# Sorting the first part's tokens for a mixture of experts from one cross step earlier, in smaller pieces

**Profiler page.** One profiled execution on the slowest core, in us unless ns is written; L12 is line 12 of the kernel. 1 busy time (PEld: TensorE's weight loads), 2 busy tenths in 40 slices (PEclk: granted clock), 3 DMA queues, 4 the chain that ended last, 5 costly groups with the idle time before them and its releaser, 6 DMA issues.

```text
span 714.5 us, 25721 instructions
## 1 busy us (share of the span) xinstructions
PE 651.0 (91%) x10344; PEld 553.7 (77%) x10344; DVE 535.3 (75%) x1391; ACT 412.6 (58%) x974; POOL 323.3 (45%) x338
## 2 busy tenths in 40 slices
PE   6999999988999999999999885985989999999992
PEld 3777777777899899999999775974757777778771
DVE  7899999966787788888788886663575444687895
ACT  3677776644666666666666453553555555556651
POOL 4457666426333333322222127674006706743781
PEclk9999999999999999999999997997999999999997
DMA  8322220003100000000000001115002273322222
GB/s 265 85 65 56 58 65 24 4 2 97 41 25 24 17 25 24 10 9 11 10 9 11 11 6 41 39 35 163 17 27 75 82 196 86 85 69 61 63 67 74
DMA packets 52162, 38.10 MB, mean 53 GB/s; under 512 B 4048, under 2 KB 48592, under 8 KB 52048
## 3 DMA queue, kind: packets, MB, share of 16 engines
q1 hardware_dynamic: 47952, 28.07, 13.7%
q0 software_dynamic: 4096, 8.40, 4.0%
HBM read 19.94 MB, written 16.52 MB: 51 GB/s over the span
## 4 chain that ended last, share of the span: by engine, by line
PE 69%; DVE 16%; POOL 6%; issue 4%; ACT 3%; DMA 1%; POOLq 0%; ACTq 0%; DVEq 0%
PE banks L1119 5%; POOL x_sorted L537 5%; PE banks L170 4%; PE banks L962 4%; PE banks L989 4%; PE banks L226 4%; PE banks L963 3%; PE banks L964 3%; PE banks L999 3%; PE banks L147 3%; PE banks L1121 3%; PE banks L1010 3%; PE banks L1120 3%; DVE ff_hidden L1345 2%; PE banks L1140 2%
## 5 line engine op out<-in xcount | busy, mean ns | idle before, releaser
L1608 POOL TENSOR_TENSOR ca_prob<-ca_prob,ca_rsum 128x1024 f32<-128x1024 f32 x32 | 60.9, 1905 | 169.9 <-DVE ca_rsum L1247 169.8
L1345 DVE TENSOR_TENSOR ff_hidden<-ff_gated,banks 128x256 f32<-128x256 f32 x110 | 46.0, 419 | 60.8 <-ACT ff_gated L1546 59.9
L322 POOL TENSOR_TENSOR sa_prob<-sa_logit,sa_top 128x512 f32<-128x512 f32 x64 | 65.4, 1043 | 57.6 <-DVE sa_top L270 54.6
L1632 POOL DMA_INDIRECT ff_back<-y_sorted,rt_pos x64 | 61.6, 962 | 53.8 <-DMA y_sorted<-ff_rows 35.4
L537 POOL DMA_INDIRECT x_sorted<-act,rt_pos x64 | 61.9, 967 | 45.8 <-DVE rt_pos L521 27.1
L962 PE MATMUL banks<-ca_t_hi,ca_wqk 128*128 128x256 f32 x256 | 77.9, 304 | 3.8 <-issue 2.0
L1546 ACT ACTIVATE ff_gated<-banks 128x256 f32<-128x256 f32 x110 | 42.2, 384 | 54.6 <-PE banks L1121 54.4
L963 PE MATMUL banks<-ca_t_hi,ca_wqk 128*128 128x256 f32 x256 | 73.5, 287 | 0.0
L964 PE MATMUL banks<-ca_t_lo,ca_wqk 128*128 128x256 f32 x256 | 73.5, 287 | 0.0
L1483 ACT ACTIVATE ca_o<-banks 128x512 fp32r<-128x512 f32 x64 | 34.8, 596 | 51.5 <-PE banks L1010 51.5
L1235 DVE TENSOR_REDUCE ca_top<-banks 128x8 f32<-128x512 f32 x64 | 41.0, 682 | 26.6 <-PE banks L989 26.6
(11 more groups left out here) (210 smaller groups left out, 1968.9 us busy)
## 6 DMA issues: line engine op xcount, KB each, us to landing
x_sorted<-zeros SPq DMA_DIRECT2D x9, 512.0 KB, 3.3
ff_rows<-x_sorted SPq DMA_DIRECT2D x8, 512.0 KB, 6.9
y_sorted<-ff_rows SPq DMA_DIRECT2D x8, 512.0 KB, 4.4
ca_cn<-in_ctx SPq DMA_DIRECT2D x16, 128.0 KB, 2.2
ca_w_raw<-in_L_ffn_We SPq DMA_DIRECT2D x16, 128.0 KB, 2.2
out<-ff_total SPq DMA_DIRECT2D x7, 256.0 KB
w<-in_L_ffn_We SPq DMA_DIRECT2D x2, 512.0 KB, 5.0
x_sorted<-act,rt_pos POOLq DMA_INDIRECT x64, 2.2
```

The costliest lines, as they stand in the source:

```text
L322: nc.gpsimd.tensor_tensor(heads(prob[:, i % 2, part]), heads(logit[:, i % 2, part]), over_keys(top[:, i % 2, hs]), ALU.subtract).then_inc( ...
L1345: nc.vector.tensor_tensor(hidden[:, n % 2, :], gated[:, n % 2, :], ps_u[n % 2][:, FF:2 * FF], ALU.mult).then_inc(f["mul"], 1)
L1608: nc.gpsimd.tensor_tensor(heads(prob[:, p, :]), heads(prob[:, p, :]), over_keys(rsum[:, p, :]), ALU.mult).then_inc(s["norm"], 1)
L1632: nc.gpsimd.indirect_dma_start(back[half][:, kth, t, :], None, h["y"], bass.IndirectOffsetOnAxis(h["pos"][:, kth, t:t + 1], 0)).then_inc(h ...
```

**Timings so far.**

| | before |
|---|---|
| time, median of 3 (lowest to highest) | 716.22 us (715.72 to 717.61) |
| profiled execution: its time, its span | 716.27 us, 714.5 us |
| mean granted TensorE clock | 0.975 |
| busy share of the span: PE, DVE, ACT, POOL | 91%, 75%, 58%, 45% |
| chain that ended last: PE, DVE, POOL, issue | 69%, 16%, 6%, 4% |
| L537, the sends: busy, mean of one | 61.9 us for 64, 967 ns |

**Task.**

```python
def ffn(x, Wg, Ws1, Ws3, Ws2, We1, We3, We2):          # N_ROUTED = 8, TOP_K = 2, FF_DIM = 256
    xf = x.reshape(-1, 128)                            # 4096 tokens
    gates = sigmoid(xf @ Wg)
    vals, idx = top_k(gates, 2)
    vals = vals / vals.sum(axis=-1, keepdims=True)
    w = zeros((T, 8)).at[arange(T)[:, None], idx].add(vals)
    shared = silu(xf @ Ws1) * (xf @ Ws3) @ Ws2
    h = silu(einsum('td,edf->tef', xf, We1)) * einsum('td,edf->tef', xf, We3)
    routed = einsum('tef,efd,te->td', h, We2, w)
    return (shared + routed) / 3

x = layernorm(x + self_attention(x, ...))              # 16 heads, alibi, causal
x = layernorm(x + cross_attention(x, ctx, ...))        # 16 heads of 64, Wq, Wk, Wv with bias, Wu
x = layernorm(x + ffn(x, ...))
```

**Patch.** The stages of the sort are cut into smaller functions. ScalarE's exponential of the first part's logits and the first three operations of the sort (best_gate) move to step 11. In step 12 three operations (best_expert) come ahead of values_low, five and two (second_expert, count_tokens) ahead of softmax_in, and five (own_rank, gate_values) at the end. In step 13 expert_blocks stands ahead of values_low and positions ahead of softmax_in; block_experts moves from the end of step 13 into step 14. The two operations that the rank sums need come before those of the weights, so COUNTED is 13. The second part keeps its places, with own_rank beside gate_values.

```diff
--- before.py
+++ after.py
@@ -399,7 +399,7 @@
 SPLIT = (18, 14)
 BLOCKS = tuple((n * P * 2 + E * (P - 1)) // P for n in SPLIT)
 CHUNKS = (((0, 7), (7, 15), (15, 23), (23, 31), (31, 39), (39, BLOCKS[0])), ((0, 8), (8, 16), (16, 24), (24, 32), (32, BLOCKS[1])))
-COUNTED = 17
+COUNTED = 13
 PLACED = 29
 SORTED = 32
 
@@ -436,12 +436,27 @@
     return h
 
 
-def largest(nc, then, r, h, k, source, chosen):
-
-    n = h["size"]
-    best = h["best"][:, k, :]
-    then(nc.vector.tensor_reduce(best, source, AX.X, ALU.max))
-    then(nc.vector.tensor_tensor(chosen[:, :, :], source, over_keys(best, E), ALU.is_equal))
+def sigmoid(nc, then, r, h):
+
+    gate = flat(r["gate"][:, h["tiles"], :])
+    then(nc.vector.tensor_scalar(gate, gate, 1.0, None, ALU.add))
+    then(nc.vector.reciprocal(gate, gate))
+
+
+def source_of(r, h, k):
+
+    return r["rest"][:, 0:h["size"], :] if k else r["gate"][:, h["tiles"], :]
+
+
+def largest_gate(nc, then, r, h, k):
+
+    then(nc.vector.tensor_reduce(h["best"][:, k, :], source_of(r, h, k), AX.X, ALU.max))
+
+
+def first_of_largest(nc, then, r, h, k):
+
+    n, chosen = h["size"], h["pick" if k else "sel"]
+    then(nc.vector.tensor_tensor(chosen[:, :, :], source_of(r, h, k), over_keys(h["best"][:, k, :], E), ALU.is_equal))
 
     then(nc.vector.tensor_tensor_scan(flat(r["count"][:, 0:n, :]), flat(r["keep"][:, 0:n, :]), flat(chosen[:, :, :]), 0.0,
                                       ALU.mult, ALU.add))
@@ -449,20 +464,26 @@
                                         in1=flat(chosen[:, :, :]), op0=ALU.is_equal, op1=ALU.mult))
 
 
-def best_expert(nc, then, r, h):
-
-    gate = flat(r["gate"][:, h["tiles"], :])
-    then(nc.vector.tensor_scalar(gate, gate, 1.0, None, ALU.add))
-    then(nc.vector.reciprocal(gate, gate))
-    largest(nc, then, r, h, 0, r["gate"][:, h["tiles"], :], h["sel"])
-
-
-def second_expert(nc, then, r, h):
+def without_best(nc, then, r, h):
 
     rest = r["rest"][:, 0:h["size"], :]
     then(nc.vector.scalar_tensor_tensor(out=flat(rest), in0=flat(h["sel"][:, :, :]), scalar=-4.0,
                                         in1=flat(r["gate"][:, h["tiles"], :]), op0=ALU.mult, op1=ALU.add))
-    largest(nc, then, r, h, 1, rest, h["pick"])
+
+
+def best_gate(nc, then, r, h):
+    sigmoid(nc, then, r, h)
+    largest_gate(nc, then, r, h, 0)
+
+
+def best_expert(nc, then, r, h):
+    first_of_largest(nc, then, r, h, 0)
+
+
+def second_expert(nc, then, r, h):
+    without_best(nc, then, r, h)
+    largest_gate(nc, then, r, h, 1)
+    first_of_largest(nc, then, r, h, 1)
 
 
 def gate_values(nc, then, r, h):
@@ -481,6 +502,10 @@
                                  ALU.add))
     then(nc.vector.tensor_tensor_scan(flat(h["upto"][:, :, :]), flat(h["keep_t"][:, :, :]), flat(h["chosen"][:, :, :]), 0.0,
                                       ALU.mult, ALU.add))
+
+
+def own_rank(nc, then, r, h):
+
     then(nc.vector.tensor_tensor(h["rank"][:, :, :], h["upto"][:, :, :], h["chosen"][:, :, :], ALU.subtract))
 
 
@@ -1309,17 +1334,25 @@
                     variance(i - 2)
                 if i >= 3:
                     logits(i - 3, bank("x2", 0))
+                if i == FIRST_SORT:
+                    sort(0, best_expert)
+                if i == FIRST_SORT + 1:
+                    sort(0, expert_blocks)
+                if i == FIRST_SORT + 2:
+                    sort(0, block_experts)
                 if i >= 1:
                     values_low(i - 1, 0, bank)
                     values_low(i - 1, 1, bank)
                 keys(i, 3)
                 if i >= 2:
                     x2(i - 2)
+                if i == FIRST_SORT - 1:
+                    dve.wait_ge(halves[0]["l_exp"], 1)
+                    sort(0, best_gate)
                 if i == FIRST_SORT:
-                    dve.wait_ge(halves[0]["l_exp"], 1)
-                    sort(0, best_expert, second_expert)
+                    sort(0, second_expert, count_tokens)
                 if i == FIRST_SORT + 1:
-                    sort(0, expert_blocks, positions)
+                    sort(0, positions)
                 softmax_in(i, 0)
                 if i >= 1:
                     values_low(i - 1, 2, bank)
@@ -1329,9 +1362,7 @@
                     low_in(i + 1)
                 softmax_in(i, 1)
                 if i == FIRST_SORT:
-                    sort(0, gate_values, count_tokens)
-                if i == FIRST_SORT + 1:
-                    sort(0, block_experts)
+                    sort(0, own_rank, gate_values)
 
             def x_low(n):
                 dve.wait_ge(f["hi"], n + 1)
@@ -1403,8 +1434,8 @@
                 if n == RANKED:
                     ranks_in(nc, dve, halves[1], late_bank("ranks", 1)[:, 0:2 * E])
 
-            sorting = {RANKED - 4: (best_expert,), RANKED - 3: (second_expert,), RANKED - 2: (count_tokens,),
-                       RANKED - 1: (gate_values,), RANKED: (expert_blocks,), RANKED + 1: (positions,), RANKED + 2: (block_experts,)}
+            sorting = {RANKED - 4: (best_gate, best_expert), RANKED - 3: (second_expert,), RANKED - 2: (count_tokens,),
+                       RANKED - 1: (own_rank, gate_values), RANKED: (expert_blocks,), RANKED + 1: (positions,), RANKED + 2: (block_experts,)}
             early, late = [SHARED - SPLIT[0] + t for t in range(SPLIT[0])], [SHARED + t - 2 for t in range(SPLIT[0], PAIRS)]
 
             const["dve"](dve)
@@ -1506,8 +1537,6 @@
                     queries(i, 0)
                 if i >= 1:
                     exps(i - 1, 1)
-                if i == FIRST_SORT:
-                    exp_logits(halves[0])
                 queries(i, 1)
                 if i >= 1:
                     prob_in(i - 1, 0, bank)
@@ -1518,6 +1547,8 @@
                 if i >= 1:
                     values_high(i - 1, 0, bank)
                     values_high(i - 1, 1, bank)
+                if i == FIRST_SORT - 1:
+                    exp_logits(halves[0])
                 queries(i, 3)
                 if i >= 1:
                     prob_in(i - 1, 2, bank)
```

**Outcome.** Faster: a run takes 0.64% less time than it did.

| | before | after |
|---|---|---|
| time, median of 6 (lowest to highest) | 717.02 us (715.72 to 718.74) | 713.53 us (712.10 to 713.80) |
| ratio, 95% interval | | 0.9936 (0.9918 to 0.9954) |
| profiled execution: its time, its span | 716.27, 714.5 us | 712.10, 710.3 us |
| start of step 12 (DVE's first ca_qk) to the first send | 37.65 us | 32.38 us |
| start of step 12 to the last norm that stands behind sends | 98.73 us | 95.11 us |

The kernel became 3.5 us faster by the medians; the ratio of 0.9936 is 4.6 us of 717.02, and its interval spans 3.3 to 5.9 us. The last three rows tell where, counted from the same instruction in both traces: 5.27 us are won by the first send, 1.65 us of them are lost among the sends, and what follows differs by 0.19 us.

A forecast was written before the change was run, and what follows sets the result against it. The prediction took the placing of the positions, which starts GpSimd's chain of 36 sends, to set the time. Savings of 2.9 + 1.0 + 1.2 = 5.1 us led to 711.2 us, in 709.6 to 713.2.

The forecast's parts named there:

- TensorE's wait for the first sorted rows: At the end of the 36 sends: TensorE's 8.1 us wait for x_first stays, since TensorE's side shortens at least as much.
- three operations of about 1.7 us: Step 11, the step before the sort: they just fit in DVE's 1.94 us gap, part of 2.86 us leaving the block.
- three of about 1.2 us: Step 12, ahead of values_low: they just fit in DVE's 1.20 us gap, part of 2.86 us leaving the block.
- The way to a slower kernel: Step 11: full gaps stall it some 6 us; with 4.1 us saved, 718.1 us; chance of slower 0.02.
- 1.29 us wait for turned inputs: Step 12, DVE waiting for inputs that TensorE delivers late: most of it should go, say 1.0 us.
- The five operations of expert_blocks: Step 13: about 1.3 us of the 3.7 us before the first send go into the 1.20 us gap, saving 1.2 us.
- the length of the chain of sends: GpSimd, 36 sends with the norms between them, from the first send on: its length stays.
- block_experts, whose move to step 14: Moved one step later, it still finds TensorE's experts far off; no cost was counted.

**Why the prediction was right, and what it missed.**

**Forecast and measurement.** The prediction was 711.2 us, in 709.6 to 713.2: a gain of about 5.0 us on the 716.22 us that it counted from. The changed kernel took 713.53 us beside a kernel before at 717.02. That is 3.5 us less by the medians and 4.6 by the ratio, and the ratio's interval, 3.3 to 5.9 us, holds the gain that was forecast. The median itself lies 0.3 us above the range; the kernel before was 0.8 us slower in these runs than in those that the forecast started from.

**The main cause.** The kernel became faster because the first send of sorted rows starts 5.27 us sooner against the start of step 12, at 32.38 instead of 37.65 us; 3.62 us of this reach the last norm (GpSimd's scaling of the softmax) behind the sends. From the first send on GpSimd's 36 sends, with the norms between them, lead to TensorE's wait for the first sorted rows, which stayed at 8.1 us. That the sends carry the gain is shown: with all of DVE's work in its new place and only the first send held until 38.15 us, the time was 1.0008 (0.9991 to 1.0024) of the kernel before, although step 12 was as short as in the changed kernel, 21.25 us.

**The gaps.** The prediction said that three operations of about 1.7 us fit in the 1.94 us in which DVE waits for TensorE's scores in step 11, and three of about 1.2 us in the 1.20 us gap of step 12. They did: 0.44 and 0.21 us of idle time are left ahead of the instructions that close these gaps. Moving the first three alone made the first send 2.96 us sooner and the kernel 0.9960 (0.9943 to 0.9976) of before, which the whole change, 0.9936 (0.9918 to 0.9954), can't be told from. The way to a slower kernel, that full gaps would stall TensorE in step 11, did not come about: the step took 19.43 us instead of 19.35.

**The wait that goes too.** Of DVE's 1.29 us wait for turned inputs, 1.0 us was expected to vanish. All of it did, and moving only the first three operations was enough: 2.96 us is their 1.69 us and this wait, within 0.02 us. A late DVE cost twice, once by its own operations and once by what TensorE delivered late because of it.

**The next step.** The five operations of expert_blocks, put into the gap of step 13, were to save 1.2 us. With them put back the first send came 1.21 us later.

**What it missed.** The terms added up to 5.1 us, close to the 5.27 of the first send. But the prediction took the length of the chain of sends as fixed, and in the profiled executions it grew from 61.08 to 62.73 us, counted from the first send to the last norm. Of these 1.65 us, 1.43 are in step 15, from the norm to GpSimd's next y_scale (a root for the layer norm, which waits for work of TensorE and DVE): 7.10 us instead of 5.67. There TensorE had waited 2.54 us for the norm instead of 1.95, its granted clock behind the wait averaged 0.67 instead of 1.00, and a matmul of 256 columns took 0.41 us instead of 0.28. That the clock sets this stretch is shown by all six profiled kernels: with a clock of 1.00 it took 5.67 to 5.69 us in four of them, with 0.67 and 0.69 it took 7.10 and 7.21 in the other two.

The 0.67 is a mean of the clock's two levels, 2.4 and 1.2 GHz. The Trainium skill, "TensorE: Matmul & The Clock Gate", section "Part 1: The HAM clock gate", says that the low level is the default and that activity lifts it. The traces agree: with TensorE waiting in step 14 the clock was 0.50 up to the first norm's release, and from y_scale on, with TensorE at work without a gap, it was 1.00 again.

Why TensorE's wait in step 15 grew is told by the traces and was not tried apart. Counted from y_scale in step 14, TensorE reached the wait 0.34 us sooner, after 15.48 us instead of 15.82, because its clock had come back sooner behind the wait of step 14 (four small matmuls took 0.51 us instead of 0.86); GpSimd reached the norm 0.26 us later. The 0.26 us alone did not do it: with the sends held back they were there too, and the wait was 2.02 us at a clock of 1.00. The sooner return stands in both executions whose clock fell in step 15 (0.51 us for the four matmuls) and not in the other four (0.74 to 0.86). So the 1.43 us may belong to the execution that was profiled and not to the kernel; there is no second profile of the changed kernel to tell.

The 0.26 us goes with block_experts, whose move to step 14 the prediction counted as free; it was not moved alone. The first operation of y_scale there took 0.45 or 0.46 us in the four profiled kernels in which block_experts runs on DVE beside it, and 0.20 in the two in which it doesn't. With expert_blocks beside the y_scale of step 13 that operation took 0.25 us, with expert_blocks put back 0.19. Why GpSimd is slower then isn't shown.

**What to carry to other kernels.**

Look for the event that the rest of the kernel hangs on, here the first send, and count what a change does in time up to that event; here a step that was 4 us shorter gained nothing while the sends were held. An idle gap can be filled almost to the brim if its closer is another engine (1.50 of 1.94 us here), and the work taken out of the crowded place saved its own time and the wait that it caused. Then go along the chain behind the event, and look at what other engines do beside it: here a wait 0.59 us longer was followed by a stretch 1.43 us longer at a lower clock. Profile a kernel more than once before such a stretch is put down to it.

**What the runs showed of the hardware.**

Five profiled kernels had TensorE wait with little else to do in step 15. After waits of 1.83, 1.95 and 2.02 us the clock stayed at 1.00; after 2.54 us, twice, it averaged 0.67 and 0.69 over the next 5.1 and 5.2 us. What is granted after one wait isn't fixed, though: behind the wait of 7.2 us in step 14 the stretch to y_scale took 7.79 us in one execution and 6.99 in another, with the same instructions on TensorE. A small operation of GpSimd (128x2) took 0.45 or 0.46 us instead of 0.20 when an operation of DVE over 128x344 ran beside it. That is one execution of each kernel, and differences of a microsecond in a single span should not be read as those of the kernels.
